# A gated cross-attention layer with a LoRA feed-forward: SyncE issues the maxima's transfers behind the store of y, queries move per unit, x is normalised earlier in step 3

## The chip, the cores and the metric

The kernel runs on one core of a Trainium2 chip. The core has TensorE (matrix products into PSUM), VectorE, ScalarE and GpSimd (elementwise work), SyncE (here only an issuer of transfers) and 16 DMA engines. The engines run on their own instruction streams and meet at semaphores. The metric is the time on the device in microseconds; three runs of the kernel before gave 1116.54 to 1118.89, median 1117.89.

## The reference

Eight sequences of 256 rows by 1024 are normalised, attend to a context of the same shape (32 query heads in 8 groups of 4, 32 columns per head), and are added back with a gate; then a second normalisation, a base matrix plus two of eight low-rank experts per row, and a second gate.

```python
Q = _layernorm(x) @ Wq + bq;  K = ctx @ Wk + bk;  V = ctx @ Wv + bv
scores = jnp.einsum('bhgqd,bhkd->bhgqk', Q, K) * scale
w = jax.nn.softmax(scores, axis=-1)
y = jnp.einsum('bhgqk,bhkd->bhgqd', w, V)      # back to (B, S, 1024)
x = x + jnp.tanh(g_xattn[0]) * (y @ Wo + bo)
weights, selected = jax.lax.top_k(_layernorm(x) @ gate_w.T, 2)
x = x + jnp.tanh(g_ffn[0]) * (base + 2.0 * lora)
```

## The kernel before, in words

Every matrix product of the projections is made in three passes: each operand is split into a high part (rounded by ScalarE) and a low part (the rest, mostly by VectorE), and the passes are high by high, high by low and low by high.

The first phase is a loop over the 8 sequences (batches). The first and the last batch are written out, batches 1 to 6 are one loop body. A batch has 8 steps, one per head group ("unit"), and the steps are software-pipelined: in step s TensorE makes the scores of unit s+1 (`scores`, L654), half a projection of the queries some units ahead (`q_proj`, L636), the weighted sums of unit s-1 (`pv`, L685 and L689), and the transposed scores of unit s (`scores_t`, L672), with a piece of the next batch's keys and values (`kv_piece`, L602 and L606) in between. `XT_STEP` is 4: in steps 0 to 3 the projections are those of the batch's own units 4 to 7, from step 5 on those of the next batch; step 4 transposes the next batch's normalised x instead (`x_transpose`, L622). A projection alternates between two PSUM banks `pj`, so it waits for VectorE to have freed one (`pj_free`).

The softmax works as follows. VectorE reduces the scores to negated maxima (L1098) and splits them (`maxima`, L1110, L1112). TensorE transposes them (`maxima_t`, L662), ScalarE copies the result into `mT` (L918), and two transfers of 4 KB put them as two extra rows under the stacked queries `Qstack` (L921, issued by ScalarE, so on ScalarE's own queue q10). The transposed scores then come out with the maximum already subtracted, and ScalarE takes four exponentials per unit (`exps`, L909), f = 0 to 3. The transposed scores f = 2 and 3 reuse the banks of 0 and 1 and so wait for the exponentials 0 and 1. GpSimd adds halves of the probabilities (L537), `pv` sums them, VectorE makes y (`y_out`, L1118 and L1122).

Queries make a detour: ScalarE and VectorE write high and low parts into `Qhl` (L900, L1069), SyncE stores them in a scratch in HBM (L363) and loads them back in stacked form (L373), two units ("a pair") at a time. SyncE issues all of its transfers in the order of the code, and each wait in between holds what stands behind it. It also loads x and the context of the next batch in steps 0 and 1, and in the last batch the output weights Wo (L321), y (L400) and the weights of the second phase. In each step it stores y of the unit before (L379).

x of the next batch is normalised in place by ScalarE (`x_apply`, L928): at the end of step 3, behind its exponentials. The statistics come from VectorE in steps 2 and 3 (`ln_stats`), behind y; GpSimd makes scale and shift from them (L512 to L523) in step 3.

The second phase (L709 on) multiplies y by Wo, normalises again, routes and applies the feed-forward; the change does not touch it.

Of the kernel before, what the change touches and what calls it, by code (L numbers as in the profile page):

```python
# [31 lines left out]
P = 128  # L32
# [51 lines left out]
def build(nc, x, ctxT, wq, wkv, wo, fwT, lbT, bq, bk, bv, bo, bb, gx, gf, out):  # L84
    ctx_ = ExitStack()
    with ctx_:
# [17 lines left out]
        q_dram = nc.dram_tensor("q_scratch", (2, 2, P, 2, T), F32, kind="Internal").ap()  # L104
# [32 lines left out]
        Qhl = sb(phase, "Qhl", [P, 2, 2, 2, T], F32R)  # L137
# [176 lines left out]
        def _(sp):  # L314
# [44 lines left out]
            def queries_out(b, pair):  # L359

                sp.wait_ge(pj_free, pj_q(b, 2 * pair + 1) + 1)
                for m in range(2):
                    sp.dma_start(q_dram[pair % 2, m], Qhl[:, pair % 2, :, m, :].bitcast(F32)).then_inc(q_st[pair % 2], DMA)  # L363

            def queries_in(b, pair):

                if not (isinstance(b, int) and b == 0 and pair < 2):
                    sp.wait_ge(st_full, E_FILLS * (NKV * b + 2 * pair - 2))
                    sp.sem_inc(slots_read, 1)
                sp.wait_ge(q_st[pair % 2], 2 * DMA * (2 * b + pair // 2 + 1))  # L370
                at = 2 * (pair % 2)
                for quad, h in enumerate((HI, LO, HI)):
                    sp.dma_start(Qstack[32 * quad:32 * quad + 32, at:at + 2, :, :].rearrange("p m g t -> p (m g) t").bitcast(F32),  # L373
                                 q_dram[pair % 2][:, :, h, :].rearrange("m (g d) t -> d (m g) t", g=G))\
                        .then_inc(qs_ld[pair % 2], DMA)
# [5 lines left out]
            queries_out(0, 0)  # L381
            queries_in(0, 0)
            keys_out(0, 0)
            keys_in(0, 0)
            keys_out(0, 1)
            queries_out(0, 1)
# [20 lines left out]
            def first_loads(s):  # L407

                if s == 4:
                    sp.wait_ge(kv_full, KV_FILLS * B)  # L410
                    sp.dma_start(bias[:, 0, :], bo.to_broadcast([P, D])).then_inc(bias_ld, DMA)
                    sp.dma_start(bias[:, 1, :], bb.to_broadcast([P, D])).then_inc(bias_ld, DMA)
                    for a in range(2):
                        sp.wait_ge(k_st[a], DMA * B)
                    load_x1(0, 0)
                if s == 5:
                    load_wb(0)
                if s == 6:
                    load_wb(1)
                    for n in range(2):  # L420
                        sp.wait_ge(q_st[n], 2 * DMA * 2 * B)
                    load_x1(0, 1)
                    load_wb(WB_LB)
                if s == 7:
                    load_wb(2)
                    load_wb(3)

            def batch(b, first, last):
                for s in range(NKV):
                    u1 = unit_before(b, s, 1, first)  # L430
                    if s % 2 == 0 and not (last and s == 6):
                        pair = (1 + s // 2) % 4
                        queries_in(b + (s == 6), pair)
# [27 lines left out]
                    if s % 2 == 1 and not (last and s > 3):  # L461
                        pair = (2 + s // 2) % 4
                        queries_out(b + (s > 3), pair)
# [29 lines left out]
        def _(pool):  # L493
# [91 lines left out]
        def _(pe):  # L585
# [40 lines left out]
            def q_proj(b, m, half):  # L626

                if half == 0:
                    if isinstance(b, int) and b == 0:
                        pe.wait_ge(wqlo_ok[m // 2], 1)  # L630
                    pe.wait_ge(pj_free, pj_q(b, m) - 1)
                if m == 0:
                    pe.wait_ge(pj_free, pj_x(b, 2 * half + 1) + 1)
                for k in range(half * HK, (half + 1) * HK):
                    for w, h in ((HI, HI), (HI, LO), (LO, HI)):
                        last = nc.tensor.matmul(pj[m % 2][:, 0:T], W1[w][:, k, m * P:(m + 1) * P], xnT[:, h, k, :],  # L636
                                                start=k == 0 and w == HI and h == HI,
                                                stop=k == KC - 1 and w == LO)
                if half == 1:
                    last.then_inc(pj_full, 1)  # L640

            def scores(b, s, f):

                qc, pair = f // 2, f % 2
                if f == 0 and s % 2 == 0:
                    pe.wait_ge(qs_ld[(s // 2) % 2], STACK * DMA * (2 * b + s // 4 + 1))
# [4 lines left out]
                if f == 0 and not (isinstance(b, int) and b == 0 and s == 0):  # L651
                    pe.wait_ge(mt_ok, unit(b, s))
# [88 lines left out]
            def batch(b, first, last):  # L741
                for s in range(NKV):
                    u1 = unit_before(b, s, 1, first)
                    n1 = unit_after(b, s, last)
                    if n1:
                        scores(*n1, 0)
# [34 lines left out]
                    if s == XT_STEP:  # L781
                        x_transpose(b + 1, 2)
                        x_transpose(b + 1, 3)
                    elif s < XT_STEP:
                        q_proj(b, s + AHEAD, 1)
                    else:
# [92 lines left out]
        def _(act):  # L879
# [15 lines left out]
            def q_hi(b, m):  # L895
                pair = m // 2
                if m % 2 == 0 and not (isinstance(b, int) and b == 0 and pair < 2):
                    act.wait_ge(q_st[pair % 2], 2 * DMA * (2 * b + pair // 2))
                act.wait_ge(pj_full, pj_q(b, m) + 1)
                nc.scalar.activation(Qhl[:, pair % 2, HI, m % 2, :], pj[m % 2][:, 0:T], ACT.Identity,  # L900
# [11 lines left out]
            def maxima_out(b, s):  # L912
# [6 lines left out]
                act.wait_ge(mt_ok, unit(b, s) + 1)  # L919
                for h in (HI, LO):  # L920
                    act.dma_start(Qstack[ROWS + h:ROWS + h + 1, s % AHEAD, :, :].bitcast(F32)  # L921
                                  .rearrange("o g (c t) -> o (g c) t", c=TC),
                                  mT[TC * G * h:TC * G * (h + 1), at, :]).then_inc(m_ld[at], DMA)
# [125 lines left out]
        def _(dve):  # L1049
# [15 lines left out]
            def q_lo(b, m):  # L1065

                pair = m // 2
                dve.wait_ge(qhi_ok, unit(b, m) + 1)
                nc.vector.scalar_tensor_tensor(Qhl[:, pair % 2, LO, m % 2, :], pj[m % 2][:, 0:T],  # L1069
                                               bq_sb[:, m:m + 1], Qhl[:, pair % 2, HI, m % 2, :].bitcast(F32),  # L1070
# [110 lines left out]
            def batch(b, first, last):  # L1181
                for s in range(NKV):
# [16 lines left out]
                    if u1:  # L1199
                        y_out(*u1)  # L1200
# [3 lines left out]
                    if s in (2, 3) and not last:  # L1204
                        ln_stats(b + 1, s - 2)
# [187 lines left out]
```

## Time and profile before

| | before |
|---|---|
| median of 3 runs | 1117.89 us |
| profiled execution: time, span | 1120.26 us, 1118.4 us |
| busy: TensorE, VectorE, ScalarE, GpSimd | 1017.8, 653.0, 307.1, 238.6 us |
| granted TensorE clock, mean | 0.963 |
| DMA share (page, 3): q1 (SyncE), q10 (ScalarE) | 37.2%, 0.2% |

In the page's 40 slices the first phase fills about the first 25. A time of a wait says how long an engine was idle ahead of an instruction and what ended that; since engines work in parallel, only waits of the engine that sets the pace cost time. PE is TensorE, PEld its weight loads, DVE VectorE, ACT ScalarE, POOL GpSimd, SP SyncE; "ACTq" and "SPq" rows are an engine's own issuing of transfers. The granted clock is 1.00 at 2.4 GHz and 0.50 at 1.2 GHz.

### The profile page before, as it was taken

Reading aid. Unit: us, or ns where it says so; the run is one execution under the profiler, and the core shown is the slowest. Engines: PE = TensorE matmul, PEld = TensorE weight load, DVE = VectorE, ACT = ScalarE, POOL = GpSimd, SP = SyncE. Lnnn points to the kernel's source line nnn. Section 1 sums busy time; section 2 is a strip of 40 time slices with the busy share of each in tenths; the row PEclk is TensorE's granted clock in tenths of the full one; section 3 lists DMA queues with packets and bytes.
Section 4 is the critical chain, followed back from the end, with each engine's and each line's share of the span. In section 5 each row is a group of like instructions: output and inputs, shape, how many; then the busy total and the mean of one; then the engine's idle time right before and its main releaser. Section 6 shows DMA issues by size and latency. Waiting matters only on the chain.

```text
span 1118.4 us, 19397 instructions
## 1 busy us (share of the span) xinstructions
PE 1017.8 (91%) x7056; PEld 870.9 (78%) x7056; DVE 653.0 (58%) x1200; ACT 307.1 (27%) x561; POOL 238.6 (21%) x228
## 2 busy tenths in 40 slices
PE   7888988989988988988989878899999999999998
PEld 6867767767767767767767655799999999999997
DVE  4475666566665665666666767855544454454453
ACT  5333343342343333333333433301100001000100
POOL 3442331331332332322422322100000000000000
PEclk8998999999999989989989978999999999999999
DMA  9643534543453452552542865111212211111110
GB/s 304 175 123 97 162 104 98 150 118 90 142 135 82 149 129 71 156 122 71 174 108 68 235 188 216 39 57 57 72 60 69 80 58 56 56 56 56 56 38 38
DMA packets 104064, 120.70 MB, mean 108 GB/s; under 512 B 7776, under 2 KB 94944, under 8 KB 103520
## 3 DMA queue, kind: packets, MB, share of 16 engines
q1 hardware_dynamic: 101984, 119.73, 37.2%
q10 hardware_dynamic: 2048, 0.53, 0.2%
q8 instruction: 21, 0.34, 0.1%
q14 instruction: 11, 0.09, 0.0%
HBM read 81.96 MB, written 37.75 MB: 107 GB/s over the span
## 4 chain that ended last, share of the span: by engine, by line
PE 73%; ACT 6%; ACTq 6%; DMA 5%; DVE 5%; issue 3%; SPq 1%; POOL 1%; DVEq 0%; POOLq 0%
PE pj L636 15%; PE sc L709 15%; PE pj L827 12%; PE kvb L827 6%; PE sc L654 5%; PE pvb L685 5%; ACTq L921 5%; PE tb L672 5%; ACT probT L909 3%; PE pvb L689 2%; DVE rsum L1118 2%; ACT xb L928 2%; PE kvb L602 2%; PE pj L862 2%; DMA q_scratch<-Qhl 1%
## 5 line engine op out<-in xcount | busy, mean ns | idle before, releaser
L1098 DVE TENSOR_REDUCE negmax<-sc 128x2 f32<-128x512 f32 x256 | 164.8, 685 | 170.9 <-PE sc L654 170.8
L537 POOL TENSOR_TENSOR psum_k<-probT 128x512 f32<-128x512 f32 x128 | 163.6, 1294 | 405.9 <-ACT probT L909 405.9
L636 PE MATMUL pj<-xnT,W_hi 128*128 128x256 f32 x1024 | 196.2, 290 | 11.7 <-DVE xnT L1090 9.9
L636 PEld LDWEIGHTS pj<-xnT,W_hi 128*128 128x128 f32 x1024 | 159.7, 192 | 35.5 <-issue 19.8
L909 ACT ACTIVATE probT<-tb 128x512 f32<-128x512 f32 x256 | 139.3, 595 | 127.9 <-issue 88.8
L709 PE MATMUL sc<-W_hi,yhl 128*128 128x512 f32 x480 | 154.7, 398 | 0.0
L636 PE MATMUL pj<-xnT,W_lo 128*128 128x256 f32 x512 | 145.2, 284 | 0.0
L672 PE MATMUL tb<-Qstack,Kstack 98*128 98x512 f32 x256 | 104.8, 461 | 40.0 <-ACT probT L909 36.8
L827 PE MATMUL pj<-Wb_hi,x2T 128*128 128x386 f32 x512 | 134.0, 342 | 0.0
L1118 DVE RECIPROCAL rsum<-pvb 128x256 f32<-128x256 f32 x64 | 112.2, 1753 | 21.3 <-PE pvb L689 21.2
L709 PEld LDWEIGHTS sc<-W_hi,yhl 128*128 128x128 f32 x480 | 90.0, 187 | 21.8 <-issue 0.4
L654 PE MATMUL sc<-Kstack,Qstack 96*128 96x256 f32 x512 | 90.9, 302 | 11.4 <-DMA Qstack<-q_scratch 6.7
L636 PEld LDWEIGHTS pj<-xnT,W_lo 128*128 128x128 f32 x512 | 98.3, 192 | 0.0
L672 PEld LDWEIGHTS tb<-Qstack,Kstack 98*128 98x128 f32 x256 | 42.4, 189 | 70.2 <-ACT probT L909 61.8
L900 ACT ACTIVATE Qhl<-pj,bq_sb 128x256 fp32r<-128x256 f32 x64 | 30.5, 476 | 236.1 <-PE pj L636 236.1
L709 PE MATMUL sc<-W_lo,yhl 128*128 128x512 f32 x240 | 94.8, 395 | 0.0
L827 PEld LDWEIGHTS pj<-Wb_hi,x2T 128*128 128x128 f32 x512 | 93.3, 188 | 0.5
L654 PEld LDWEIGHTS sc<-Kstack,Qstack 96*128 96x128 f32 x512 | 77.3, 203 | 20.4 <-issue 10.5
L570 POOL TENSOR_TENSOR veps<-mv,eps 128x1 f32<-128x1 f32 x16 | 5.3, 334 | 373.3 <-DVE mv L1232 373.3
L827 PE MATMUL pj<-Wb_lo,x2T 128*128 128x386 f32 x256 | 84.3, 338 | 0.0
L685 PE MATMUL pvb<-probT,V 128*32 128x256 f32 x1024 | 72.5, 404 | 1.0 <-ACT probT L909 1.0
L827 PE MATMUL kvb<-Wb_hi,x2T 128*128 128x388 f32 x256 | 67.8, 340 | 2.4 <-DVE x2T L1251 1.6
(120 smaller groups left out, 1521.7 us busy)
## 6 DMA issues: line engine op xcount, KB each, us to landing
Qstack<-q_scratch SPq DMA_DIRECT2D x96, 256.0 KB, 4.3
q_scratch<-Qhl SPq DMA_DIRECT2D x64, 256.0 KB, 2.6
xb<-x SPq DMA_DIRECT2D x16, 512.0 KB, 5.8
ctxb_raw<-ctxT SPq DMA_DIRECT2D x16, 512.0 KB, 5.4
yT_scratch<-y_sb SPq DMA_DIRECT2D x64, 128.0 KB, 1.8
yraw<-yT_scratch SPq DMA_DIRECT2D x16, 512.0 KB, 4.8
x<-x SPq DMA_DIRECT2D x16, 512.0 KB, 3.4
out<-x SPq DMA_DIRECT2D x16, 512.0 KB, 2.6
```

The lines of the kernel that those rows point to most:

```text
L537: nc.gpsimd.tensor_tensor(psum_k[:, g, :], probT[:, s % 2, 0, g, :], probT[:, s % 2, 1, g, :], ALU.add).then_inc(pk_ok, 1)
L636: last = nc.tensor.matmul(pj[m % 2][:, 0:T], W1[w][:, k, m * P:(m + 1) * P], xnT[:, h, k, :], start=k == 0 and w == HI and h == HI, stop=k ...
L654: last = nc.tensor.matmul(sc[f % 2][:, i * T:(i + 1) * T], Qstack[0:ROWS, s % AHEAD, 2 * pair + i, qc * P:(qc + 1) * P], Kstack[0:ROWS, s, ...
L672: nc.tensor.matmul(tb[f % 2][:], Kstack[0:ROWS_M, s, kc * P:(kc + 1) * P], Qstack[0:ROWS_M, s % AHEAD, 2 * pair:2 * pair + 2, :].rearrange ...
L685: nc.tensor.matmul(pvb[DH * g:DH * (g + 1), 0:T], V[:, kc, s * DH:(s + 1) * DH], probT[:, s % 2, kc, g, :], start=kc == 0, stop=kc == TC - 1)
L709: last = nc.tensor.matmul(banks[h][:], yhl[:, c, y_, k, :], W1[w][:, k, h * 512:(h + 1) * 512], start=k == 0 and y_ == HI and w == HI, sto ...
L827: last = nc.tensor.matmul(f_bank[g][:, 0:F_AT[g + 1] - F_AT[g]], x2T[:, a, k, :], Wb[w][:, k, F_AT[g]:F_AT[g + 1]], start=k == 0 and (a, w ...
L900: nc.scalar.activation(Qhl[:, pair % 2, HI, m % 2, :], pj[m % 2][:, 0:T], ACT.Identity, bias=bq_sb[:, m:m + 1]).then_inc(qhi_ok, 1)
L909: nc.scalar.activation(probT[:, s % 2, kc, 2 * pair:2 * pair + 2, :].rearrange("p g t -> p (g t)"), tb[f % 2][:], ACT.Exp, scale=SCALE).th ...
L921: act.dma_start(Qstack[ROWS + h:ROWS + h + 1, s % AHEAD, :, :].bitcast(F32) .rearrange("o g (c t) -> o (g c) t", c=TC), mT[TC * G * h:TC * ...
L1098: nc.vector.tensor_reduce(negmax[:, s % 2, qc, 2 * pair:2 * pair + 2], sc[f % 2][:].rearrange("p (g k) -> p g k", g=2), axis=AX.X, op=ALU.max,
L1118: nc.vector.reciprocal(rsum[:], pvb[:, T:2 * T]).then_inc(rs_ok, 1)
```

## The change

Six things are done together. The maxima's transfers are issued by SyncE (`maxima_in`), in each step behind the store of y, and ScalarE issues none any more. Queries are stored and loaded one unit at a time, with four slots instead of two pairs. ScalarE normalises x in step 3 ahead of that step's queries, maxima and exponentials instead of behind them; VectorE takes the statistics in steps 1 and 2, the second ahead of y, and GpSimd's scale and shift come in step 2. In step 4 TensorE transposes the second half of x ahead of the weighted sums, and VectorE makes its low parts ahead of y. TensorE drops the wait for the `mT` copy ahead of the scores where the order implies it. At the start the first projections wait for the high weights only, and unit 0's takes its passes with low weights last.

```diff
+            def queries_out(b, m):
+                sp.wait_ge(pj_free, pj_q(b, m) + 1)
+                sp.dma_start(q_dram[m % AHEAD], Qhl[:, m % AHEAD].bitcast(F32)).then_inc(q_st[m % 2], DMA)
+            def queries_in(b, m):
+                sp.wait_ge(q_st[m % 2], DMA * (4 * b + m // 2 + 1))
                 for quad, h in enumerate((HI, LO, HI)):
+                    sp.dma_start(Qstack[32 * quad:32 * quad + 32, m % AHEAD, :, :].bitcast(F32),
+                                 q_dram[m % AHEAD][:, h, :].rearrange("(g d) t -> d g t", g=G)).then_inc(qs_ld[m % 2], DMA)
+            def maxima_in(b, s):
+                at = s % 2
+                sp.wait_ge(mt_ok, unit(b, s) + 1)
+                for h in (HI, LO):
+                    sp.dma_start(Qstack[ROWS + h:ROWS + h + 1, s % AHEAD, :, :].bitcast(F32)
...
                     if u1:
                         store_y(*u1)
+                    if n1:
+                        maxima_in(*n1)
+                    for q in q_made(b, s, last):
+                        queries_out(*q)
...
-                    if s == 3 and not last:
+                    if s == 2 and not last:
                         rstd_of(b + 1)
                         shift_of(b + 1)
...
-                    if isinstance(b, int) and b == 0:
-                        pe.wait_ge(wqlo_ok[m // 2], 1)
+                        pe.wait_ge(wqhi_ok[m // 2], 1)
...
-                if f == 0 and not (isinstance(b, int) and b == 0 and s == 0):
+                if f == 0 and mt_wait:
                     pe.wait_ge(mt_ok, unit(b, s))
...
                     if s == XT_STEP and not last:
                         kv_piece(b + 1, s - 1)
+                        x_transpose(b + 1, 2)
+                        x_transpose(b + 1, 3)
                     if u1:
                         pv(*u1)
...
-                act.wait_ge(mt_ok, unit(b, s) + 1)
-                for h in (HI, LO):
-                    act.dma_start(Qstack[ROWS + h:ROWS + h + 1, s % AHEAD, :, :].bitcast(F32)
...
                         k_hi(b + 1, (s - 3) // 2)
+                    if s == 3 and not last:
+                        for c in range(TC):
+                            x_apply(b + 1, c)
...
-                    if s == 3 and not last:
-                        for c in range(TC):
-                            x_apply(b + 1, c)
...
-                    if u1:
-                        y_out(*u1)
                     if s == XT_STEP and not last:
                         x_lo(b + 1, 2)
                         x_lo(b + 1, 3)
-                    if s in (2, 3) and not last:
-                        ln_stats(b + 1, s - 2)
+                    if s == 2 and not last:
+                        ln_stats(b + 1, 1)
+                    if u1:
+                        y_out(*u1)
+                    if s == 1 and not last:
+                        ln_stats(b + 1, 0)
```

ScalarE's order in steps 3 and 4 of batch 0, before: the keys' copy, the queries' copy, the copy into `mT` with its two transfers, four exponentials, and the normalising of x (`xb`) at the end.

```order
L886 ACTIVATE Khl<-kvb,bk_sb 128x256
L900 ACTIVATE Qhl<-pj,bq_sb 128x256
L918 ACTIVATE mT<-sc 16x128
L921 DMA Qstack<-mT 1x8x128 x2
L909 ACTIVATE probT<-tb 128x512 x4
L928 ACTIVATE xb<-xb,shift,rstd 128x1024 x2
L892 ACTIVATE xnT<-pj 128x512 x4
```

The same place after:

```order
L907 ACTIVATE Khl<-kvb,bk_sb 128x256
L943 ACTIVATE xb<-xb,shift,rstd 128x1024 x2
L920 ACTIVATE Qhl<-pj,bq_sb 128x256
L938 ACTIVATE mT<-sc 16x128
L929 ACTIVATE probT<-tb 128x512 x4
L913 ACTIVATE xnT<-pj 128x512 x4
```

The normalising has moved from behind the exponentials to ahead of the queries' copy, and no transfer stands between the copy into `mT` and the exponentials.

SyncE's order in the last batch, before, from the loads of its step 0 on: queries and keys in, Wo, y, then stores of y, queries out and in.

```order
L373 DMA Qstack<-q_scratch 32x8x256 x3
L356 DMA Kstack<-k_scratch 32x4x256 x3
L321 DMA W_raw<-wo 128x8x256 x2
L400 DMA yraw<-yT_scratch 128x8x128 x2
L379 DMA yT_scratch<-y_sb 128x256 x2
L363 DMA q_scratch<-Qhl 256x1x256 x2
L373 DMA Qstack<-q_scratch 32x8x256 x3
```

The same place after:

```order
L368 DMA Qstack<-q_scratch 32x4x256 x3
L356 DMA Kstack<-k_scratch 32x4x256 x3
L321 DMA W_raw<-wo 128x8x256 x2
L408 DMA yraw<-yT_scratch 128x8x128 x2
L382 DMA yT_scratch<-y_sb 128x256
L376 DMA Qstack<-mT 1x8x128 x2
L362 DMA q_scratch<-Qhl 128x512
L368 DMA Qstack<-q_scratch 32x4x256 x3
L382 DMA yT_scratch<-y_sb 128x256
```

Each store of y is now followed by two transfers of maxima and one unit's queries, and these stand behind the loads of Wo and y in SyncE's order.

## Rows read from the trace of the kernel before

**Rows 1.** Busy time by stretch: length, engines' busy us, PEclk, DMA share, GB/s.

```profile
328.00:410.00 82.00, 72.50 (x603) 59.18 (x602) 51.62 (x87) 29.74 (x60) 26.37 (x24) 0.96 0.45 119
640.00:690.00 50.00, 38.27 (x245) 26.54 (x243) 34.04 (x42) 17.41 (x29) 13.07 (x10) 0.83 0.58 173
```

**Rows 2.** TensorE's waits: who was waited for, us, times, longest.

```profile
PE tb L672 <- ACT probT L909: 36.8, 48, 0.8
PE pj L622 <- ACT xb L928: 20.4, 8, 2.7
PE pj L636 <- DVE xnT L1090: 9.9, 7, 1.4
PE sc L654 <- DMA Qstack<-q_scratch: 6.7, 2, 3.6
```

**Rows 3.** Timeline of TensorE, an ordinary step: start, us, operation, [idle before].

```profile
353.57 0.65 PE L654 MATMUL sc<-Kstack,Qstack 96*128 96x256 f32 x4
...
357.47 0.51 PE L636 MATMUL pj<-xnT,W_hi 128*128 128x256 f32 x2
...
359.02 0.71 PE L672 MATMUL tb<-Qstack,Kstack 98*128 98x512 f32 x2
...
360.88 0.28 PE L606 MATMUL kvb<-Wkv_lo,ctxb_hi 128*128 128x256 f32 x1
361.92 0.99 PE L672 MATMUL tb<-Qstack,Kstack 98*128 98x512 f32 x2 [0.76 <-ACT probT L909]
362.82 0.71 PE L654 MATMUL sc<-Kstack,Qstack 96*128 96x256 f32 x4
```

**Rows 4.** Timeline of ScalarE in the same batch.

```profile
328.41 2.36 ACT L928 ACTIVATE xb<-xb,shift,rstd 128x1024 f32<-128x1024 f32 x2
...
361.27 2.28 ACT L909 ACTIVATE probT<-tb 128x512 f32<-128x512 f32 x4 [1.46 <-issue]
...
405.95 0.48 ACT L900 ACTIVATE Qhl<-pj,bq_sb 128x256 fp32r<-128x256 f32 x1 [4.80 <-PE pj L636]
```

**Rows 5.** Timeline of TensorE, step 4 of that batch.

```profile
327.71 0.65 PE L654 MATMUL sc<-Kstack,Qstack 96*128 96x256 f32 x4
330.90 1.97 PE L622 MATMUL pj<-ident,xb 128*128 128x128 f32 x8 [2.53 <-ACT xb L928]
...
337.90 1.09 PE L622 MATMUL pj<-ident,xb 128*128 128x128 f32 x8
...
340.98 0.50 PE L636 MATMUL pj<-xnT,W_hi 128*128 128x256 f32 x2 [1.41 <-DVE xnT L1090]
...
342.97 0.64 PE L654 MATMUL sc<-Kstack,Qstack 96*128 96x256 f32 x4
```

**Rows 6.** Busy time by stretch, two microseconds of step 4.

```profile
335.00:336.00 1.00, 1.00 (x6) 0.98 (x5) 0.75 (x3) 0.00 (x0) 0.00 (x0) 0.50 1.13 219
336.00:337.00 1.00, 1.00 (x14) 0.47 (x16) 0.00 (x0) 0.00 (x0) 0.00 (x0) 0.61 0.98 185
```

**Rows 7.** Timeline of TensorE, last batch.

```profile
625.09 0.63 PE L672 MATMUL tb<-Qstack,Kstack 98*128 98x512 f32 x2
625.56 0.64 PE L654 MATMUL sc<-Kstack,Qstack 96*128 96x256 f32 x4
...
630.75 0.73 PE L672 MATMUL tb<-Qstack,Kstack 98*128 98x512 f32 x2 [1.22 <-DMA Qstack<-mT]
```

**Rows 8.** Timeline of ScalarE's queue, last batch.

```profile
624.46 1.29 ACTq L921 DMA_DIRECT2D Qstack<-mT  x2
```

**Rows 9.** Timeline of SyncE's queue.

```profile
360.07 0.37 SPq L379 DMA_DIRECT2D yT_scratch<-y_sb  x1
...
622.85 7.70 SPq L400 DMA_DIRECT2D yraw<-yT_scratch  x2
```

**Rows 10.** The page's transfers: issuer, count, KB each, us to landing.

```profile
Qstack<-q_scratch SPq DMA_DIRECT2D x96, 256.0 KB, 4.3
q_scratch<-Qhl SPq DMA_DIRECT2D x64, 256.0 KB, 2.6
```

More of the change, by code:

```diff
@@ L357, in keys_in @@
                                  k_dram[a][:, h, :].rearrange("(j d) t -> d j t", j=4)).then_inc(ks_ld[a], DMA)
[L359 to L371, printed above, removed]
[L372 to L375 removed]
+            def queries_out(b, m):
[3 more added lines that the diff above has]
+                sp.wait_ge(q_st[m % 2], DMA * (4 * b + m // 2 + 1))
+                for quad, h in enumerate((HI, LO, HI)):
+                    sp.dma_start(Qstack[32 * quad:32 * quad + 32, m % AHEAD, :, :].bitcast(F32),
[5 more added lines that the diff above has]
+                    sp.dma_start(Qstack[ROWS + h:ROWS + h + 1, s % AHEAD, :, :].bitcast(F32)
+                                  .rearrange("o g (c t) -> o (g c) t", c=TC),
+                                  mT[TC * G * h:TC * G * (h + 1), at, :]).then_inc(m_ld[at], DMA)
             def store_y(b, s):
@@ L381, in _ @@
             queries_out(0, 0)
+            queries_out(0, 1)
             queries_in(0, 0)
             keys_out(0, 0)
+            queries_in(0, 1)
             keys_in(0, 0)
+            queries_out(0, 2)
             keys_out(0, 1)
-            queries_out(0, 1)
+            queries_out(0, 3)
+            queries_in(0, 2)
+            maxima_in(0, 0)
             def load_wb(i):
@@ L420, in first_loads @@
                     for n in range(2):
-                        sp.wait_ge(q_st[n], 2 * DMA * 2 * B)
+                        sp.wait_ge(q_st[n], DMA * 4 * B)
                     load_x1(0, 1)
@@ L430, in batch @@
                     u1 = unit_before(b, s, 1, first)
-                    if s % 2 == 0 and not (last and s == 6):
-                        pair = (1 + s // 2) % 4
-                        queries_in(b + (s == 6), pair)
+                    n1 = unit_after(b, s, last)
+                    if not (first and s == 0) and s <= XT_STEP:
+                        sp.wait_ge(st_full, E_FILLS * unit(b, s))
+                        sp.sem_inc(slots_read, 1)
+                    if s <= XT_STEP:
+                        queries_in(b, s + AHEAD - 1)
+                    elif s >= XT_STEP + 2 and not last:
+                        sp.wait_ge(st_full, E_FILLS * unit(b, s))
+                        sp.sem_inc(slots_read, 1)
+                        if s == XT_STEP + 2:
+                            queries_in(b + 1, 0)
+                        queries_in(b + 1, s - XT_STEP - 1)
                     if s == (0 if last else 2):
@@ L633, in q_proj, with scores @@
                     pe.wait_ge(pj_free, pj_x(b, 2 * half + 1) + 1)
[L634 to L638, printed above, removed]
+                passes = ((HI, HI), (HI, LO), (LO, HI))
+                order = [(k, w, h) for k in range(half * HK, (half + 1) * HK) for w, h in passes]
+                if isinstance(b, int) and b == 0 and m == 0:
+                    order.sort(key=lambda at: at[1] == LO)
+                for k, w, h in order:
+                    if isinstance(b, int) and b == 0 and half == 0 and (k, w) == (0, LO):
+                        pe.wait_ge(wqlo_ok[m // 2], 1)
+                    last = nc.tensor.matmul(pj[m % 2][:, 0:T], W1[w][:, k, m * P:(m + 1) * P], xnT[:, h, k, :],
+                                            start=k == 0 and w == HI and h == HI, stop=k == KC - 1 and w == LO)
                 if half == 1:
                     last.then_inc(pj_full, 1)
-            def scores(b, s, f):
+            def scores(b, s, f, mt_wait=False):
                 qc, pair = f // 2, f % 2
-                if f == 0 and s % 2 == 0:
-                    pe.wait_ge(qs_ld[(s // 2) % 2], STACK * DMA * (2 * b + s // 4 + 1))
+                if f == 0:
+                    pe.wait_ge(qs_ld[s % 2], STACK * DMA * (4 * b + s // 2 + 1))
                 if f == 0 and s % 4 == 0:
@@ L745, in batch @@
                     if n1:
-                        scores(*n1, 0)
+                        scores(*n1, 0, last or first and s == 0)
                         scores(*n1, 1)
@@ L895, in q_hi @@
             def q_hi(b, m):
-                pair = m // 2
-                if m % 2 == 0 and not (isinstance(b, int) and b == 0 and pair < 2):
-                    act.wait_ge(q_st[pair % 2], 2 * DMA * (2 * b + pair // 2))
+                if not (isinstance(b, int) and b == 0 and m < AHEAD):
+                    act.wait_ge(q_st[m % 2], DMA * (4 * b + m // 2 - 1))
                 act.wait_ge(pj_full, pj_q(b, m) + 1)
-                nc.scalar.activation(Qhl[:, pair % 2, HI, m % 2, :], pj[m % 2][:, 0:T], ACT.Identity,
+                nc.scalar.activation(Qhl[:, m % AHEAD, HI, :], pj[m % 2][:, 0:T], ACT.Identity,
                                      bias=bq_sb[:, m:m + 1]).then_inc(qhi_ok, 1)
```

21 lines of the change are left out of this document (6 added, 15 removed).

## The prediction

> **What bounds the kernel now.** Read first the busy time by stretch [rows 1]. In a batch of the first phase TensorE works 72.50 of 82.00 us; VectorE has 51.62, ScalarE 29.74, GpSimd 26.37. So TensorE sets the pace and about a ninth of a batch is its idle time; the last batch, 640 to 690 us, is worse, at a granted clock of 0.83. Second phase: untouched by the diff, so it only moves along.
>
> Next, TensorE's waits [rows 2]. The two large entries name ScalarE: 36.8 us in 48 waits for the exponentials, 20.4 us in 8 for the normalised x; then 9.9 us for the low part of x. Queries in transfer cost it 6.7 us, in two waits.
>
> Third, TensorE's order inside one ordinary step, scores at 353.57 to scores at 362.82, 9.25 us [rows 3]. The last matmul on the context starts at 360.88, its neighbours come 0.12 us apart, so the two late transposed scores could start at 361.00. They start at 361.92, and the next scores 0.90 us after them, because the second of the two waits again. The exponential they wait for started at 361.27, after 1.46 us in which ScalarE had nothing but its own issuing to do [rows 4]: the two small transfers of the maxima, 1.29 us on ScalarE's queue [rows 8].
>
> Fourth, step 4, where the next batch's x is transposed [rows 5]: 327.71 to 342.97, 15.26 us. TensorE stands 2.53 us because ScalarE normalises x only then (2.36 us from 328.41 [rows 4]); it then runs at clock 0.50, the 1.2 GHz level, to about 336.8 (0.61 is the mean from 336 to 337 [rows 6]); then 1.41 us more go by for the low part of x, which VectorE makes behind y.
>
> **The change part by part.**
>
> *Maxima's transfers leave ScalarE.* The 1.29 us ahead of the exponentials go. Started at 359.9 (361.27 less the 1.46, and a little), at 0.6 us each (2.28 for four), the first would end near 360.5 and the second near 361.1, against 361.00 and 361.2 when TensorE asks: the wait is gone, with about 0.1 us to spare. Per step that is 361.92 − 361.00 = 0.92, and the pair followed by scores takes 0.47 where nothing waits (625.09 to 625.56 [rows 7]) instead of 0.90, so 0.43 more: 1.35. Bounds: 0.76 (only the idle time shown) to 1.35; I take 1.25 for the thin margin. 48 times: **−60 us** (−37 to −65).
>
> *x normalised earlier in step 3, statistics a step earlier, both pairs of transposes ahead of the weighted sums, their low parts ahead of y.* In step 3 ScalarE idles 4.80 us before the queries' copy [rows 4], so 2.36 us hide there; if that cover went, all of it would fall on the copy, the maxima and the exponentials behind. The statistics move to steps 1 and 2, ahead of y in step 2: VectorE's 51.62 us stand against a batch of about 67, so they fit, and what is late behind them is only y. Step 4 is then an ordinary step without wait (9.25 − 1.30 = 7.95) less one half projection (357.47 to 359.02, 1.55) plus two sets of transposes at 1.09 [rows 5]: 8.6. Saved 15.26 − 8.6 = 6.7, seven times: **−47 us** (−30 for the two idle times alone, −49).
>
> *Maxima's transfers arrive on SyncE, behind the store of y.* That store is issued at 360.07 in 0.37 us [rows 9], and the maxima are copied at 359.8, so y costs them little. The issues (1.29 us by the row on ScalarE) end at about 361.7, with queries_out waiting behind them. The next step's transposed scores need the rows 359.02 − 353.57 = 5.45 us after the scores begin, that is 5.8 us after the second issue starts (361.1). The traced landings of larger transfers are 4.3 and 2.6 us [rows 10]; the one landing of maxima that TensorE waited for came at about 630.7, 6.3 us after the first issue at 624.46 [rows 7, 8], under bulk loads. I take no wait in ordinary steps.
>
> Here the Trainium skill speaks against the change: "DMA: Bandwidth & Descriptors", section "Queues, rings and completion order", says SyncE's and ScalarE's transfers lie in separate rings on the same 16 DMA engines, that an engine takes turns between rings, and that within one ring descriptors are consumed in order. By that rule the maxima lose their turn of their own and stand behind every load that SyncE issued. No row here shows it for maxima on SyncE's queue; where it bites is the first rival.
>
> *Queries per unit.* Half as many bytes per transfer, twice as many transfers in. In step 5 two units' queries are made and the first is needed at the start of step 7. In an ordinary step's times: y at 360.07, both maxima out by 361.7, query out 2.6 to land, three issues in at the store's 0.37, 4.3 to land: about 8 us after the step's end, against a step of 7.95 [rows 3, 10]. So no wait, or a short one. With the statistics' and the loads' shorter lead, I charge 1 us per batch for lost cover, between 0 and 2: **+7 us** (0 to 14).
>
> *Start.* The first projection begins before the low weights exist, queries of unit 0 leave alone, and the first maxima are queued ahead of the context's loads: **−2 us** (0 to −5).
>
> *Last batch.* SyncE issues 2 MB of Wo and 1 MB of y there, and its queue is stuck 7.70 us on y, until 630.55 [rows 9]. So the maxima of unit 1, which today leave at 624.46 [rows 8], leave no earlier than that and wait for the 3 MB ahead. I expect TensorE, which today waits 1.22 us there [rows 7], to stand about 6 us more and then run at the lower clock. Against that go the waits for queries (6.7 in 2 [rows 2]), each with its stretch at clock 0.50, and part of the late last maxima. A stretch like that costs 2.9 us: 336.8 less 330.90 [rows 5, 6], halved. Net **−2 us** (−12 to +9).
>
> Sum: −60 − 47 + 7 − 2 − 2 = −104. The profiled execution took 1120.26 us (span 1118.4), so 1016.3; the median of the runs, 1117.89, lies 2.4 us under it, so **1014 us**.
>
> **The rivals.**
>
> *A: maxima and context stand behind the loads.* In steps 0 and 1 SyncE loads 2 MB for the next batch; with steps of 8 us the same bytes come faster. If the maxima or the context's halves come 1 to 2 us late twice a batch, part of it at the lower clock, that is 4 us a batch, 28 in all, and up to 6 more in the last batch. For it: landings of 6.3 us under load [rows 7, 8]. Against it: DMA engines are busy only 0.45 of a batch [rows 1], about 0.55 after. Time: 1040, between 1026 and 1056. By the skill's rule on rings, this rival is the likelier one.
>
> *B: the exponentials' wait only changes its name.* TensorE reaches the transposed scores and waits as long for maxima or for VectorE's reductions; only step 4 pays. 1014 + 60 = 1074. For it: VectorE at 52 of some 67 us. Against it: in rows 3 nothing else waits in the step.
>
> *C: slower.* One mechanism: the maxima land after TensorE needs them in every step, because they stand behind y and the queries on one queue. It decides from a landing 7.7 us after the second issue: 1.9 us late in each of 8 steps eats the 15 us a batch gained. Were each wait 2.5 us, as in step 4 today, and each followed by a stretch at 0.50 (2.9 us), it is 8 × 5.4 = 43 a batch, +28 net, seven times: about 1310. Against it: the 5.8 us allowed are over twice the store's and the query's 2.6.
>
> *D: more than forecast:* no lost cover, start and last batch at their good ends: 988 to 1002.
>
> That the change would not do what it says I rule out for ScalarE: its queue holds no maxima issue any more.
>
> **How the numbers follow.** Forecast 0.65 (1002 to 1026), A 0.18, B 0.08, C 0.03, D 0.06. From 1002 to 1048 about 0.8 is held. A measurement of this kernel can tell 0.2% (2.2 us) from no change; all but C are far faster, so faster 0.96, same 0.01, slower 0.03.
>
> **What would show it.** Step by step: TensorE's entry for exponentials under 5 us; the one for normalised x near 2.4 (the start); step 4 near 8.6 us and clock 1.00 in it; a batch near 67 us; ScalarE's 4.80 us idle in step 3 down by 2.4; a wait of 5 to 8 us for the maxima of unit 1 in the last batch, with 0.50 after it. Wrong would be: waits for maxima or context inside the loop (A), a new name at the same place with steps still over 9 us (B), or a clock below 0.9 across the first phase (C).

## The result and the profile after

The changed kernel takes 1012.83 us (median of 4 runs, 1011.25 to 1013.99) against 1118.05 us for the kernel before in the same comparison: ratio 0.9059, 95% interval 0.9044 to 0.9075. The forecast was 1014. The profiled execution took 1012.94 us, its span is 1011.1, where before's was 1118.4: 107.3 us less.

The page after, busy times:

```profile
span 1011.1 us, 19568 instructions
...
PE 967.6 (96%) x7056; PEld 848.1 (84%) x7056; DVE 658.6 (65%) x1200; ACT 302.3 (30%) x561; POOL 244.5 (24%) x228
```

TensorE now works 96% of the span. A batch of the first phase, the last batch, and five microseconds of it, by stretch (answering [rows 1]; columns as there):

```profile
296.00:363.00 67.00, 65.81 (x603) 56.21 (x602) 52.74 (x87) 28.93 (x59) 26.48 (x22) 1.00 0.46 146
516.00:580.00 64.00, 49.87 (x398) 37.54 (x398) 49.68 (x65) 26.52 (x44) 21.14 (x14) 0.95 0.63 197
...
535.50:540.50 5.00, 4.85 (x20) 4.19 (x21) 0.48 (x1) 2.23 (x6) 1.28 (x1) 0.61 0.34 105
```

A batch takes 67.0 us instead of 82, with 1.2 us of TensorE's idle time instead of 9.5. TensorE's waits after (answering [rows 2]):

```profile
PE sc L676 <- DMA Kstack<-k_scratch: 9.5, 7, 2.3
PE tb L694 <- DMA Qstack<-mT: 8.0, 1, 8.0
...
PE pj L640 <- ACT xb L943: 2.0, 1, 2.0
```

The entry for the exponentials is gone, and that for queries too; that for x is down to the start's one. Two others have grown. The kernel before had of them:

```profile
PE sc L654 <- DMA Kstack<-k_scratch: 3.6, 2, 3.0
PE tb L672 <- DMA Qstack<-mT: 3.3, 3, 1.7
```

The 8.0 us are the maxima of unit 1 in the last batch, which the prediction had (it spoke of one landing of maxima that TensorE waited for before; there were three). The keys it had not. One of their 7 waits, 1.97 us, is at the start, where the kernel before waits as well; the other six, 7.5 us together, all stand ahead of the first scores of step 3, one in each of the batches 1 to 6. In batch 0 TensorE is idle for 0.7 us at that place too, but there the profile names no cause.

Timeline of TensorE: an ordinary step from scores to scores, then step 4 (answering [rows 3, 5]):

```profile
297.16 0.63 PE L694 MATMUL tb<-Qstack,Kstack 98*128 98x512 f32 x2
297.62 0.64 PE L676 MATMUL sc<-Kstack,Qstack 96*128 96x256 f32 x4
...
305.05 0.63 PE L694 MATMUL tb<-Qstack,Kstack 98*128 98x512 f32 x2
305.52 0.64 PE L676 MATMUL sc<-Kstack,Qstack 96*128 96x256 f32 x4
...
346.85 0.64 PE L676 MATMUL sc<-Kstack,Qstack 96*128 96x256 f32 x4
...
350.42 1.04 PE L640 MATMUL pj<-ident,xb 128*128 128x128 f32 x8
...
355.29 0.28 PE L676 MATMUL sc<-Kstack,Qstack 96*128 96x256 f32 x1
```

The step is 7.90 us (9.25 before); the scores follow the late transposed scores by 0.47 where 0.90 went by. Step 4 is 8.44 us (15.26), without a wait and without the half clock (it lies in the batch whose mean clock is 1.00 above). On ScalarE the exponentials now follow the copy of the maxima at once (answering [rows 4]):

```profile
311.51 0.25 ACT L938 ACTIVATE mT<-sc 16x128 f32<-16x128 f32 x1
311.66 1.05 ACT L929 ACTIVATE probT<-tb 128x512 f32<-128x512 f32 x2
313.38 0.60 ACT L929 ACTIVATE probT<-tb 128x512 f32<-128x512 f32 x1 [0.67 <-PE tb L694]
...
344.57 0.47 ACT L920 ACTIVATE Qhl<-pj,bq_sb 128x256 fp32r<-128x256 f32 x1 [3.17 <-PE pj L659]
```

The 1.46 us of issuing are gone, and between the pairs ScalarE now waits for TensorE (0.67 us) and not the other way round. The last row is step 3, with x normalised ahead of it: 3.17 us idle, where 4.80 were, 1.6 less and not the 2.4 forecast.

Where the 107.3 us came from, by the starts of the scores in the two timelines, in us per step (mean over the seven passes, each from step 1 of a batch to step 1 of the next):

```
start of the scores in step  1     2     3     4      5     6     7    0 (next)
before                      9.21  9.43  9.46  15.12  10.59  9.25  9.40  9.12
after                       7.93  9.90  8.20   8.44   9.32  7.89  7.91  7.94
seven passes: -98.4, of which step 4 -46.8, step 2 +3.3, the six others -54.9
up to step 1 of the first batch: 54.4 -> 50.7, -3.7
step 1 of the last batch to the first transpose of "low" in the second phase: 98.9 -> 93.7, -5.2
```

The second phase is as long as before. Step 2 alone has become longer: 9.90 us, 2.0 more than the 7.9 of an ordinary step. On average 1.2 of these are idle time at its end. SyncE's queue shows why:

```profile
328.69 0.36 SPq L382 DMA_DIRECT2D yT_scratch<-y_sb  x1
329.16 1.35 SPq L376 DMA_DIRECT2D Qstack<-mT  x2
330.62 0.37 SPq L362 DMA_DIRECT2D q_scratch<-Qhl  x1
333.58 1.28 SPq L368 DMA_DIRECT2D Qstack<-q_scratch  x3
335.12 1.25 SPq L356 DMA_DIRECT2D Kstack<-k_scratch  x3
```

and TensorE beside it, at the end of step 2:

```profile
337.27 0.63 PE L694 MATMUL tb<-Qstack,Kstack 98*128 98x512 f32 x2
338.87 0.74 PE L676 MATMUL sc<-Kstack,Qstack 96*128 96x256 f32 x4 [0.97 <-DMA Kstack<-k_scratch]
```

Unit 5's queries go out at 330.62, behind y and the maxima. SyncE waits until they have landed in memory (333.58) before it issues them back in, and the second half of the keys, whose data had been ready since the batch before, stands behind that in program order. Unit 4 is the first to need it. TensorE could begin its scores at 337.74 and begins at 338.87. The other 0.8 us lie inside the step and are not fully explained; where GpSimd's work on the context is moved (a_ctx, below), 0.4 of them are gone.

### The profile page after: what moved, and what is told of

Its sections match the earlier page's. It is cut to its first block, busy times and chain, and to the rows that moved or that the text cites. A ratio compares the mean times of both kernels' runs of the same rounds, so it can differ in the third digit from the quotient of the medians.

```text
span 1011.1 us, 19568 instructions
## 1 busy us (share of the span) xinstructions
PE 967.6 (96%) x7056; PEld 848.1 (84%) x7056; DVE 658.6 (65%) x1200; ACT 302.3 (30%) x561; POOL 244.5 (24%) x228
## 4 chain that ended last, share of the span: by engine, by line
PE 78%; DVE 9%; DMA 6%; SPq 3%; issue 2%; ACT 1%; POOL 1%; DVEq 0%; ACTq 0%; POOLq 0%
PE sc L731 16%; PE pj L659 14%; PE pj L848 13%; PE kvb L848 6%; PE sc L676 5%; PE pvb L707 5%; PE kvb L624 4%; PE tb L694 4%; DMA q_scratch<-Qhl 3%; PE kvb L620 2%; DVE rsum L1132 2%; PE pvb L711 2%; DMA Kstack<-k_scratch 2%; PE pj L883 2%; PE pj L640 1%
## 5 line engine op out<-in xcount | busy, mean ns | idle before, releaser
L555 POOL TENSOR_TENSOR psum_k<-probT 128x512 f32<-128x512 f32 x128 | 168.9, 1321 | 320.8 <-ACT probT L929 320.8
L1112 DVE TENSOR_REDUCE negmax<-sc 128x2 f32<-128x512 f32 x256 | 164.8, 685 | 93.7 <-PE sc L676 93.2
L929 ACT ACTIVATE probT<-tb 128x512 f32<-128x512 f32 x256 | 137.2, 586 | 70.6 <-PE tb L694 70.3
L676 PE MATMUL sc<-Kstack,Qstack 96*128 96x256 f32 x512 | 88.3, 290 | 13.9 <-DMA Kstack<-k_scratch 9.5
L676 PEld LDWEIGHTS sc<-Kstack,Qstack 96*128 96x128 f32 x512 | 74.4, 190 | 28.0 <-issue 17.5
L694 PE MATMUL tb<-Qstack,Kstack 98*128 98x512 f32 x256 | 86.9, 421 | 8.0 <-DMA Qstack<-mT 8.0
L707 PE MATMUL pvb<-probT,V 128*32 128x256 f32 x1024 | 68.5, 385 | 0.0
L1172 DVE TENSOR_TENSOR x<-x,bias 128x1024 f32<-128x1024 f32 x16 | 19.6, 1225 | 63.7 <-DMA x<-x 63.6
```

Of the source, the lines that this page charges most:

```text
L555: nc.gpsimd.tensor_tensor(psum_k[:, g, :], probT[:, s % 2, 0, g, :], probT[:, s % 2, 1, g, :], ALU.add).then_inc(pk_ok, 1)
L676: last = nc.tensor.matmul(sc[f % 2][:, i * T:(i + 1) * T], Qstack[0:ROWS, s % AHEAD, 2 * pair + i, qc * P:(qc + 1) * P], Kstack[0:ROWS, s, ...
L694: nc.tensor.matmul(tb[f % 2][:], Kstack[0:ROWS_M, s, kc * P:(kc + 1) * P], Qstack[0:ROWS_M, s % AHEAD, 2 * pair:2 * pair + 2, :].rearrange ...
L707: nc.tensor.matmul(pvb[DH * g:DH * (g + 1), 0:T], V[:, kc, s * DH:(s + 1) * DH], probT[:, s % 2, kc, g, :], start=kc == 0, stop=kc == TC - 1)
L929: nc.scalar.activation(probT[:, s % 2, kc, 2 * pair:2 * pair + 2, :].rearrange("p g t -> p (g t)"), tb[f % 2][:], ACT.Exp, scale=SCALE).th ...
L1112: nc.vector.tensor_reduce(negmax[:, s % 2, qc, 2 * pair:2 * pair + 2], sc[f % 2][:].rearrange("p (g k) -> p g k", g=2), axis=AX.X, op=ALU.max,
```

## The experiments

The names: M is the maxima on SyncE, X the earlier x (statistics, normalising, transposes), Q the queries per unit, with the reordered start and the dropped wait for the `mT` copy. The changed kernel is all three. Each result stands against the runs of the kernel before that were made with it (medians 1116.5 to 1119.0 us), so times from different groups of runs can differ by up to 2.5 us for that reason alone.

**M alone** (m_only), the kernel before with

```
-                act.wait_ge(mt_ok, ...); act.dma_start(Qstack[...], mT[...])   # x2, maxima_out
+                    if n1: maxima_in(*n1)          # SyncE, behind store_y, ahead of queries_out(pair)
```

> The kernel before with one part of the change: SyncE issues the maxima's transfers behind the store of y, everything else (pairs of queries, x normalised at the end of step 3) as it was. My theory, that ScalarE's issues of the maxima are what TensorE waits for at the first exponential of every step: the 48 waits of 36.8 us go, 60 us come off, 1118 becomes about 1058 (1053 to 1081), and step 4 keeps its 15 us. Rival, that another wait takes the place of this one (SyncE held by the queries of a pair, so that the maxima come late in every second step): over 1090, with a new entry for the maxima among TensorE's waits.

Measured: 1143.4 us, ratio 1.0245 (1.0178 to 1.0312): slower. My theory fell. Its rival had the number (over 1090) and the holder (SyncE with the pairs), but not the transfer that comes late: the maxima are waited for once, 8.6 us in the last batch. The exponentials' entry did go to 1.7 us, but these took its place:

```profile
PE sc L667 <- DMA Qstack<-q_scratch: 36.7, 16, 3.4
PE sc L667 <- DMA Kstack<-k_scratch: 27.4, 7, 4.7
PE pj L635 <- ACT xb L936: 27.1, 8, 3.7
```

Its SyncE, and then TensorE at the same place:

```profile
297.93 0.38 SPq L388 DMA_DIRECT2D yT_scratch<-y_sb  x1
...
300.04 1.24 SPq L363 DMA_DIRECT2D q_scratch<-Qhl  x2
303.30 1.33 SPq L373 DMA_DIRECT2D Qstack<-q_scratch  x3
```

```profile
306.77 0.63 PE L685 MATMUL tb<-Qstack,Kstack 98*128 98x512 f32 x2
309.61 0.71 PE L667 MATMUL sc<-Kstack,Qstack 96*128 96x256 f32 x4 [2.21 <-DMA Qstack<-q_scratch]
```

The kernel before, at the same place of a batch, SyncE:

```profile
369.38 0.36 SPq L379 DMA_DIRECT2D yT_scratch<-y_sb  x1
369.85 1.19 SPq L363 DMA_DIRECT2D q_scratch<-Qhl  x2
373.07 1.33 SPq L373 DMA_DIRECT2D Qstack<-q_scratch  x3
```

TensorE began the scores that need this pair at 381.61. From the store of y to them there were 12.2 us, and the pair had landed at 379.1 (the third issue at 373.9 took 5.2 us to land): 2.5 us in hand. With M the faster steps leave 9.31 us (307.24, where the transposed scores of 306.77 let TensorE go on, less 297.93), and the pair goes out 2.11 instead of 0.47 us behind y, since the two maxima are issued between. That is 4.6 us taken from 2.5, and the wait is there: 2.1 by this sum, 2.21 in the row.

The changed kernel, the same queries of unit 2, SyncE, their landing by the page, and TensorE's scores that need them:

```profile
308.15 1.28 SPq L368 DMA_DIRECT2D Qstack<-q_scratch  x3
Qstack<-q_scratch SPq DMA_DIRECT2D x192, 128.0 KB, 2.6
321.34 0.64 PE L676 MATMUL sc<-Kstack,Qstack 96*128 96x256 f32 x4
```

Here they are issued in a step earlier and have landed by about 312.0 (308.15, three issues, 2.6): some 9 us in hand. That cover is what Q brings: with it the maxima on SyncE no longer make the queries late.

**X alone** (x_only):

> The kernel before with the other part alone: the statistics one step earlier, ScalarE normalises x ahead of its exponentials of step 3, TensorE transposes all of x ahead of step 4's queries; the maxima stay with ScalarE and the queries go in pairs. My theory: step 4 falls from 15.3 to about 8.6 us, seven times, so 1118 becomes about 1071 (1069 to 1088). Rival, that step 4's time was that of the late exponentials and not of x: under 30 us come off, 1088 or more.

Measured: 1092.6 us, ratio 0.9768 (0.9714 to 0.9822). Step 4 is 9.5 us, where the theory had 8.6, 39 us less in seven; but step 2 is 10.3 and step 3 10.5 on average (from 9.4 and 9.5), with a wait of about 1.0 us for the keys in each of the seven passes (7.0 us; an eighth, 3.0, is at the start, as before) and in six of them a stretch of 3.4 us at clock 0.50 behind it. The rival had the number, but its reason, that step 4's time was not that of x, fell: x is the cause of step 4's length, and late transfers take a third of it back.

**M and X, queries still in pairs** (m_x):

> The kernel before with both of these parts, and still with the queries in pairs: what is left against the changed kernel is the queries per unit and the reordered start. If the two parts simply add, 1118 - 60 - 47 = 1011, and the queries per unit are worth nothing or cost what they cover, so 1008 to 1014. Rival, from the row of the changed kernel in which TensorE waits 1 us for the second half of the keys at the start of step 3: with pairs the queries of units 4 and 5 (256 KB, 4.3 us) stand ahead of the keys on SyncE, so the wait at that place is 2 to 4 us a batch and the time 1018 to 1030; the queries per unit then are a part of the gain.

Measured: ratio 0.9923 (0.9876 to 0.9970), about 1110 us; its ten executions ran from 1102 to 1127, with 1121 as their median, so the 1110 is uncertain by some 10 us and its profile (1119.97) is read for the names of its waits only:

```profile
PE sc L667 <- DMA Qstack<-q_scratch: 48.7, 23, 4.6
PE sc L667 <- DMA Kstack<-k_scratch: 28.1, 7, 6.2
```

Both numbers expected were off by 80 us and more; the rival had one of the two transfers, the keys, at a far too small price. The two edits that the prediction counted at -107 give some -9 or less without the third.

**All but M** (a_act; ScalarE issues the maxima again):

> The changed kernel with its first part undone: ScalarE issues the maxima again, right behind the copy. My theory: the exponentials start 1.3 us later in each of 48 or more steps, +60 us, less the 8 us that the last batch waits for the maxima behind SyncE's loads: 1060 to 1073. Rival, that a good part of that gain belongs to the earlier x or to the queries (the waits for exponentials do not come back in full): under 1045.

Measured: 1063.5 us, +50.7, with 41.4 us in 56 waits for the exponentials back, as the theory had it.

**All but X** (x_late):

> The changed kernel with only the earlier x undone (statistics, normalising and the last two transposes stand where they stood before): maxima on SyncE, queries per unit. The prediction's term says 47 us (7 steps of 15.3 instead of 8.6 us), so about 1058. Rival, from the kernel before with the earlier x alone, which gained 26 us: what x is worth is 26 us in any surrounding, so 1039. A second rival: with the queries per unit and the exponentials on time, the late x has more cover than before and costs under 20 us, below 1033.

Measured: 1065.0 us, ratio 0.9537 (0.9514 to 0.9560): +52, more than the term. Step 4 is 15.1 to 16.3 us again and the wait for the normalised x, 20.4 us before, is 28.5. Both rivals fell.

**Q alone** (q_only):

> The kernel before with only the queries per unit and the reordered start. The chain x alone 1092.6, with the queries per unit 1063.5 (ScalarE issuing the maxima in both) puts 29 us on the queries there. Theory now: the queries per unit are worth something only where a step is short enough that a pair comes late, so alone, in steps of 9.2 us and with a step of 15 us in each batch, they bring the start's 3 us and no more: 1112 to 1118. Rival: they bring the 29 us here too, 1090.

Measured: 1099.5 us, ratio 0.9836 (0.9811 to 0.9861), between the two. Inside the seven passes little changes (565.1 us where 571.1 were). Most of the gain is in the last batch: 88.9 us instead of 98.9, with the 6.7 us of waits for queries [rows 2] gone.

The eight corners, in us:

```
                        maxima by ScalarE    maxima by SyncE    M is worth
pairs, late x                1118                1143               +25
pairs, early x               1093                1110               +18
per unit, late x             1100                1065               -35
per unit, early x            1063                1013               -51
```

M costs time while the queries go in pairs and gains it when they go per unit. The three single effects (+25, -26, -18) add to -20; together the edits give -105. Q is worth 18 us alone, and about 97 when the other two are in. The corner "pairs, early x, SyncE" is the uncertain one; at the 1121 of all its runs the picture is the same, only stronger.

**Keys ahead of unit 5's queries in step 2** (a_keys):

```
+                    if s == 2 and not last:
+                        keys_in(b, 1)
                     if s <= XT_STEP:
                         queries_in(b, s + AHEAD - 1)
-                    if s == (0 if last else 2):
+                    if last and s == 0:
                         keys_in(b, 1)
```

> The changed kernel, with the second half of a batch's keys issued ahead of the queries of unit 5 in step 2 instead of behind them. My theory: the 7 waits for Kstack (9.5 us) at the start of step 3 come from SyncE standing before those queries until they have landed in memory; with the keys ahead they go, and 6 to 10 us come off 1012.8 (1003 to 1007). Rival, that the keys' own landing or VectorE's late maxima (its cast takes 1.95 us in that step) are next in line: 0 to 3 us, 1010 to 1013, with the wait renamed.

Measured: 1006.1 us, ratio 0.8997 (0.8972 to 0.9022), 6.7 less than the changed kernel. The waits in the loop are all gone; one of 1.4 us is left, that of the start, which the expectation had counted among the seven. That shows SyncE's order as their cause. What follows is VectorE, as the rival had it, but with a small price:

```profile
330.18 0.28 PE L686 MATMUL sc<-ident,mx 128*16 128x128 f32 x1 [0.33 <-DVE mx L1128]
```

**Maxima of unit 1 in the last batch issued by ScalarE** (a_lastact). First the changed kernel there, SyncE and then TensorE:

```profile
521.89 1.37 SPq L321 DMA_DIRECT2D W_raw<-wo  x2
523.38 4.76 SPq L408 DMA_DIRECT2D yraw<-yT_scratch  x2
528.19 2.82 SPq L382 DMA_DIRECT2D yT_scratch<-y_sb  x1
531.06 1.43 SPq L376 DMA_DIRECT2D Qstack<-mT  x2
```

```profile
535.48 1.22 PE L694 MATMUL tb<-Qstack,Kstack 98*128 98x512 f32 x2 [8.03 <-DMA Qstack<-mT]
```

> The changed kernel, with ScalarE issuing the maxima once only, in step 0 of the last batch. My theory: the 8.03 us that TensorE stands there come from SyncE's order (Wo, y and its store ahead of the maxima) and from the loads ahead in its queue; from ScalarE the wait falls to the 1.2 us of the kernel before, without the half clock behind it, and 1012.8 becomes about 1005 (1003 to 1008). Rival, that VectorE with W_lo is next and gives it back later in the batch: 1009 to 1013, the waits for negmax and yhl grown.

Measured: 1006.9 us, ratio 0.9026 (0.8988 to 0.9064), 5.9 less by the medians, though the interval touches the changed kernel's (0.9044 to 0.9075). By the profiles the last batch is 3.4 us shorter (90.3 for 93.7); the rest of the difference lies in the seven passes, which the edit leaves alone. Two waits stand for the one:

```profile
525.95 0.73 PE L694 MATMUL tb<-Qstack,Kstack 98*128 98x512 f32 x2 [1.79 <-DMA Qstack<-mT]
...
537.33 1.22 PE L694 MATMUL tb<-Qstack,Kstack 98*128 98x512 f32 x2 [4.33 <-DMA Qstack<-mT]
```

The first falls to 1.79 us, near the 1.2 expected, and the wait moves on to unit 2's maxima, which SyncE still issues. Neither theory had that.

**Loads of y moved from step 0 to step 1 of the last batch** (a_lateload):

> The changed kernel, with the last batch's two loads of y moved from step 0 to step 1 on SyncE, behind the maxima of unit 1. If SyncE's order alone is the cause of the 8.03 us, the maxima are issued some 6 us earlier and land behind the two Wo loads only: 1005 to 1008. If the 2 MB of Wo in the same queue hold them, the wait stays above 4 us: 1009 to 1012. If the next maxima (unit 2) now stand behind the loads of y, the wait only moves one step on: 1012 or more.

Measured: 1007.2 us, ratio 0.9011 (0.8988 to 0.9033): the time of the first answer, with the wait of the second (4.65 us). The maxima leave at 523.77 instead of 531.06 and the matmul comes at 530.36 instead of 535.48, in timelines that differ by under 2 us. So the order that put y's loads ahead is 3.4 of the 8.03 us. For the other 4.65 the two loads of Wo, still ahead, are the likely cause: the second, issued at 521.0, landed at 529.6, just ahead of the matmul. No run takes them away.

**Low part of the context on VectorE** (a_ctx; `ctx_lo` behind `maxima` in steps 1 and 2):

> The changed kernel, with the low part of the context (GpSimd, 2.4 us twice a batch) done by VectorE behind the maxima of steps 1 and 2. What it tells: VectorE's cast of the maxima, 0.17 us in most steps, took 1.1 and 1.95 us in the two steps in which GpSimd's subtraction of the context runs, and ended with it. My theory, that the two engines stand in each other's way: the cast takes 0.17 us in every step, and as VectorE takes over some 1.3 us of work in each of these steps the time stays at 1009 to 1014. Rival, that the load of the context or the queries on the DMA is the cause: the long casts stay.

Measured: 1014.6 us, ratio 0.9107 (0.9068 to 0.9146), not told apart from 0.9059; the casts are read in the last section.

**Both repairs** (best1: the keys ahead, and ScalarE issuing in steps 0 and 1 of the last batch):

> The changed kernel with the keys ahead of the queries in step 2, and the maxima issued by ScalarE in steps 0 and 1 of the last batch. If the two gains add (6.7 and 5.9 us measured apart), 1000 us; with the second step's wait (4.3 us, which had only moved on from the first) gone too, 996 to 999. Rival, that they share a bound in VectorE: 1003 to 1006.

Measured: 1001.0 us, ratio 0.8958 (0.8934 to 0.8981): faster than both kernels, 11.8 us under the changed one; the two gains (6.7 and 5.9 by the medians) nearly add. The hoped-for rest did not come, since the wait moved on once more, to unit 3's maxima:

```profile
543.05 1.22 PE L696 MATMUL tb<-Qstack,Kstack 98*128 98x512 f32 x2 [4.07 <-DMA Qstack<-mT]
```

**The same with the later loads of y** (best2):

> As the one before it, with the last batch's loads of y moved from step 0 to step 1 besides. If the loads of y still delay the maxima and the queries of steps 0 and 1 on the DMA, another 1 to 3 us come off against the one before it: 994 to 998. Rival, that the later y holds the output projection, or ScalarE's issues already cover the loads: the same or 1 to 2 us more than the one before.

Measured: 1003.9 us, ratio 0.8984 (0.8962 to 0.9007): nothing gained, as the rival said; the intervals of the two overlap.

## Why the prediction was right, and where it was not

*The total* came within 2 us, and the two large terms of the sum came at their size. *Maxima leave ScalarE*: 1.25 us a step were taken; six of the table's seven ordinary steps fell by 1.31 on average, 54.9 us in all, and the wait is gone; the seventh, step 2, did not fall. *x earlier*: -47 taken, -46.8 measured in step 4, which takes 8.44 us where 8.6 were worked out. *No wait for maxima on SyncE in ordinary steps*: right; their only entry is the last batch's. *The wait of 5 to 8 us there*: 8.03, with 0.61 as the mean clock of the 5 us behind it. *Start*: -3.7 in the profile for -2. The eight profiled kernels with the whole new start begin step 1 of the first batch at 50.3 to 51.3 us, the four with the old one at 54.1 to 55.7, so it is worth some 3 to 5 us (q_only and a_act, with the new start but the maxima on ScalarE, stand between: 53.6 and 51.7).

*Queries per unit* is the step that failed. It was priced as a loss, 1 us a batch of cover, to be looked for at the first queries of step 7. There was no wait there. A loss of that size is real (1.2 us a batch), but it sits elsewhere: at the keys, issued behind a wait for queries. The prediction asked when the queries would arrive, and not what stands behind SyncE's wait for them; that the size fits is luck. Waits in the loop for transfers that are queued on SyncE were rival A's mark. They came, for another transfer, and with a stretch at the lower clock in one batch only (136.6 to 140.1 us).

The larger miss in the same step is the other side. The prediction never asked what the old pairs would do at the new pace. The corners show it: the terms of -60 and -47 come near their size only with the queries per unit in place, and then only together (with Q, M alone gives -35, X alone -36, both -87). Rival B (1074, the wait changes its name) is nearest to what M and X do without Q, though the new names are the queries and the keys and not the maxima, and even it is some 36 us too fast. The sum came out because all parts were there, not because the parts add.

*Last batch*: -2 taken, -5.2 measured, inside its range. Q alone takes 10 us off it (q_only), and the maxima on SyncE put 3 to 6 back: it is 90.5 in a_act, 93.7 in the changed kernel, and 95.7 to 96.2 in three others with the same last batch (x_late, a_keys, a_ctx). So the gain is some 3 to 5 us.

## What to carry to other kernels

Before adding up the parts of a change, ask for each transfer what slack it has at the new step length, also for those that the change leaves alone or seems only to tidy: an edit that looks like a cost can be what the others' gains rest on. On an engine that issues transfers in order, every wait for a landing holds all that stands behind it; move what is ready ahead of the wait. Where bulk loads would stand ahead of small urgent transfers, let another engine issue the small ones in that stage (a_lastact), and look at once for the next transfer that waits.

## What the runs showed of the hardware

VectorE's cast of the maxima takes 0.17 us, except where GpSimd subtracts the context, twice a batch: there it takes 1.1 to 1.9 us in 11 of the 14 places. The kernel before has the same, 0.9 to 1.0 us in all 14. GpSimd in the changed kernel, and VectorE beside it:

```profile
323.73 2.38 POOL L546 TENSOR_TENSOR ctxb_lo<-ctxb_raw,ctxb_hi 128x1024 fp32r<-128x1024 f32 x1
...
332.43 2.38 POOL L546 TENSOR_TENSOR ctxb_lo<-ctxb_raw,ctxb_hi 128x1024 fp32r<-128x1024 f32 x1 [0.78 <-ACT ctxb_hi L948]
```

```profile
325.00 1.13 DVE L1124 CAST mx<-negmax 128x8 fp32r<-128x8 f32 x1
...
332.89 1.95 DVE L1124 CAST mx<-negmax 128x8 fp32r<-128x8 f32 x1
...
468.01 2.23 DVE L1126 TENSOR_TENSOR mx<-negmax,mx 128x8 fp32r<-128x8 f32 x1
```

The casts end at 326.13 and 334.84, with GpSimd's instruction (326.11 and 334.81), and at 468.01 the subtraction behind the cast is the one held, until 470.24 (GpSimd's, from 467.83, ends at 470.21). With that work taken from GpSimd (a_ctx), no cast of the 64 takes longer than 0.174 us:

```profile
L1122 DVE CAST mx<-negmax x64: 171/172/174, 42.0 to 575.6; 128x8 fp32r<-128x8 f32 x64
L1124 DVE TENSOR_TENSOR mx<-negmax,mx x64: 166/168/171, 42.2 to 575.8; 128x8 fp32r<-128x8 f32 x64
```

The Trainium skill, "SBUF — State Buffer", section "SBUF: two separate sides", says that VectorE and GpSimd share one pair of ports, that VectorE needs it in a 2-port perf mode, or for two inputs from SBUF while GpSimd reads SBUF, and that whichever starts first holds it for its whole instruction. These rows agree.

In the last batch a queue of their own let the maxima pass loads, but not land in less time. The kernel before issues the second load of Wo on SyncE at 622.1, and it takes 11.4 us to land, to 633.5; the maxima, issued on ScalarE 2.4 us behind it, let TensorE go on at 630.75. In a_lastact that load is issued at 519.5 and lands 8.5 us later, at 528.0; the maxima, issued at 519.07 and 520.35, let TensorE go on at 525.95. On SyncE's queue they come behind it: in a_lateload TensorE goes on at 530.36, after the second load of Wo has landed (529.6). The Trainium skill's page "DMA: Bandwidth & Descriptors", section "Queues, rings and completion order", by whose rule on rings rival A was raised, gives SyncE and ScalarE a ring each on every DMA engine, which takes turns between them; these landings agree with it.

From the first issue of the maxima to TensorE it is still 6.3 us (before) and 6.9 (a_lastact) on ScalarE's queue, against 6.6 (a_lateload) and 4.4 (the changed kernel, 531.06 to 535.48) on SyncE's. What gained in a_lastact was the issue, 12 us earlier. And in the loop, with maxima on SyncE behind x and the context in steps 0 and 1, TensorE waited for no maxima, and for the context's low part once, 0.9 us: there rival A's price did not come.
